# An expert layer whose hidden sum and output sum start from values that ScalarE writes into PSUM

## The diff under test

Within a round the sum over in heads no longer begins on VectorE for head 0 (`SEED`): ScalarE writes the gated row of that head for round r + 1 into `hid_ps`, and x W_in is then added onto it. Its gather and its dot product move a round ahead. The residual is written by ScalarE into `out_ps`, and hidden W_out is added onto it; one matmul at the start of the block primes that bank. ScalarE scales one out head (`SCALED`), which becomes the base of VectorE's out sum, so six out sums are left there, and five in sums. TensorE's matmuls with W_out wait for each half of the turned activations by itself. In round 0 the gates come before the similarities on ScalarE, and in the later rounds VectorE's maximum of the third chunk comes behind the in sums. The attention block is built with `no_gpsimd_drain=True`, and GpSimd waits there for the kept statistics. The core of the diff:

```diff
...
-        block = ctx.enter_context(nc.Block())
+        block = ctx.enter_context(nc.Block(no_gpsimd_drain=True))
...
             pool.wait_ge(fold_stored, 16 * SETS)
+            pool.wait_ge(stats_kept, 2 * B)
...
     RING = early.RING
-    FREE_OUT = 3
-    VE_HEADS, PE_HEADS = early.VE_HEADS, early.PE_HEADS
+    SEED, VE_HEADS, PE_HEADS = early.VE_HEADS[0], early.VE_HEADS[1:], early.PE_HEADS
...
     VE_OUT = tuple(h for h in range(HEADS) if h not in PE_OUT)
+    SCALED, SUM_OUT = VE_OUT[0], VE_OUT[1:]
+    FREE_OUT = len(SUM_OUT) - 4
...
+        def product_at(r, h):
+
+            first = PE_HEADS if r == 0 else (SEED, *PE_HEADS)
+            return r * HEADS + [*first, *([SEED] if r == 0 else []), *VE_HEADS].index(h) + 1
+
+        def summed_in(r, i):
+
+            return r * len(VE_HEADS) + i + 2
+
...
+            def gather_in(r, odd, h):
+                nc.gpsimd.indirect_dma_start(
+                    in_rows[:, place_in(h, odd), :], None, rows_in,
+                    bass.IndirectOffsetOnAxis(rows_now[:, r % RING, h:h + 1], 0)).then_inc(
+                        in_loaded[place_in(h, odd)], 16)
+
...
                     else:
-                        wait(pool, in_b_used, (r - 1) * len(VE_HEADS) + n - len(PE_HEADS) + 1)
-                    nc.gpsimd.indirect_dma_start(
-                        in_rows[:, place_in(h, odd), :], None, rows_in,
-                        bass.IndirectOffsetOnAxis(rows_now[:, r % RING, h:h + 1], 0)).then_inc(
-                            in_loaded[place_in(h, odd)], 16)
+                        wait(pool, in_b_used, summed_in(r - 1, n - len(PE_HEADS)))
+                    gather_in(r, odd, h)
...
                     pick(r + 1)
-                for n, h in enumerate((*PE_OUT, *VE_OUT)):
+                    pool.wait_ge(hid_seeded, r)
+                    pool.wait_ge(picked, r + 2)
+                    gather_in(r + 1, 1 - odd, SEED)
+                for h in (*PE_OUT, SCALED, *SUM_OUT):
...
                         wait(pool, out_filled, r)
+                    elif h == SCALED:
+                        wait(pool, out_scaled, r)
                     else:
-                        wait(pool, out_b_used, (r - 1) * len(VE_OUT) + n - len(PE_OUT) + 1)
+                        wait(pool, out_b_used, (r - 1) * len(SUM_OUT) + SUM_OUT.index(h) + 1)
...
                     pick(1)
+                    pool.wait_ge(in_b_used, 1)
+                    pool.wait_ge(picked, 2)
+                    gather_in(1, 1, SEED)
...
                 pe.wait_ge(kept, r + 1)
-                wait(pe, in_b_used, (r - 1) * len(VE_HEADS) + 1)
+                wait(pe, hid_seeded, r)
...
                                                w_in[:, k, n * BANK:(n + 1) * BANK],
-                                               start=(k == 0), stop=False, skip_group_check=True)
+                                               start=(r == 0 and k == 0), stop=False, skip_group_check=True)
...
             def dense_out(r):
-                pe.wait_ge(ht_emptied, len(h_bank) * (r + 1))
-                wait(pe, res_ready, r)
+                pe.wait_ge(out_seeded, r + 1)
...
                 for k in range(KF):
-                    nc.tensor.matmul(out_ps[:], hid_t[:, k, :], w_out[:, k, :], start=(k == 0), stop=False,
+                    if k % PER == 0:
+                        pe.wait_ge(ht_emptied, len(h_bank) * r + k // PER + 1)
+                    nc.tensor.matmul(out_ps[:], hid_t[:, k, :], w_out[:, k, :], start=False, stop=False,
...
             dense_in(0)
+            nc.tensor.matmul(out_ps[:], ident[:], w_in[:, 0, 0:D], start=True, stop=True,
+                             skip_group_check=True).then_inc(out_primed, 1)
...
                 act.wait_ge(picked, r + 1)
-                for n, h in enumerate(PE_HEADS):
-                    gate_in(r, n, h)
-                act.wait_ge(lin_gated, r * HEADS + len(PE_HEADS))
+                for h in PE_HEADS:
+                    gate_in(r, h)
+                act.wait_ge(lin_gated, product_at(r, PE_HEADS[-1]))
...
             def gates_in(r):
-                wait(act, in_b_used, r * len(VE_HEADS))
-                for n, h in enumerate(VE_HEADS):
-                    gate_in(r, len(PE_HEADS) + n, h)
+                wait(act, in_b_used, summed_in(r - 1, len(VE_HEADS) - 1) if r > 0 else 0)
+                for h in VE_HEADS if r > 0 else (SEED, *VE_HEADS):
+                    gate_in(r, h)
+
+            def seed_hidden(r):
+
+                gate_in(r, SEED)
+                act.wait_ge(in_b_used, summed_in(r - 1, 0) if r > 1 else 1)
+                act.wait_ge(lin_gated, product_at(r, SEED))
+                nc.scalar.activation(hid_ps[:], in_b[:, SEED, :], ACT.Copy,
+                                     scale=lin[:, SEED:SEED + 1]).then_inc(hid_seeded, 1)
             def gates_out(r):
-                for n, h in enumerate(VE_OUT):
-                    gate_out(r, len(PE_OUT) + n, h)
+                for h in (SCALED, *SUM_OUT):
+                    gate_out(r, len(PE_OUT) + h, h)
+                    if h == SCALED:
+                        wait(act, out_b_used, (r - 1) * len(SUM_OUT) + 1 if r > 0 else 0)
+                        act.wait_ge(lout_gated, r * HEADS + len(PE_OUT) + 1)
+                        nc.scalar.activation(scaled[:], out_b[:, SCALED, :], ACT.Copy,
+                                             scale=lout[:, SCALED:SCALED + 1]).then_inc(out_scaled, 1)
             def hidden(r):
-                act.wait_ge(in_b_used, (r + 1) * len(VE_HEADS))
+                act.wait_ge(in_b_used, summed_in(r, len(VE_HEADS) - 1))
...
             def residual(r, slot):
                 act.wait_ge(xn_loaded[slot], 16 * filled(r, slot))
-                wait(act, out_b_used, (r - 1) * (HEADS - len(PE_OUT)) + 1 if r > 0 else 0)
+                act.wait_ge(out_primed, 1)
+                wait(act, res_ready, r)
...
                 mean, deviation = (kept_stats[:, r // TT, r % TT, i:i + 1] for i in range(2))
-                nc.scalar.activation(x_res[:], xn[:, slot, :], ACT.Identity, bias=mean,
-                                     scale=deviation).then_inc(xres_made, 1)
+                nc.scalar.activation(out_ps[:], xn[:, slot, :], ACT.Identity, bias=mean,
+                                     scale=deviation).then_inc(out_seeded, 1)
             def diagonals_out(r):
                 wait(act, out_filled, r)
-                wait(act, out_b_used, r * len(VE_OUT))
+                wait(act, out_b_used, r * len(SUM_OUT))
...
             def step(r, slot):
+                if r == 0:
+                    gates_in(r)
...
                     similarities(r + 2, range(0, 2))
+                if r == 0:
+                    seed_hidden(1)
...
                     diagonals(r)
-                if r == 0:
-                    gates_in(r)
...
                     gates_in(r)
+                    if not nothing_after(r, 1):
+                        seed_hidden(r + 1)
...
+            def product_seed(r, slot):
+                dve.wait_ge(xn_loaded[slot], 16 * filled(r, slot))
+                dve.wait_ge(lin_gated, product_at(r - 1, SEED))
+                product_in(r, slot, SEED)
+
             def products_in(r, slot):
...
                 wait(dve, lin_gated, r * HEADS)
-                for h in (*PE_HEADS, *VE_HEADS):
+                for h in (*PE_HEADS, *VE_HEADS) if r > 0 else (*PE_HEADS, SEED, *VE_HEADS):
                     product_in(r, slot, h)
+                if r > 0 and not nothing_after(r, 1):
+                    product_seed(r + 1, (slot + 1) % RING)
...
             def sum_in(r, h):
-                if h == VE_HEADS[0]:
+                first = h == (SEED if r == 0 else VE_HEADS[0])
+                if first:
...
                 else:
-                    dve.wait_ge(in_b_used, r * len(VE_HEADS) + h)
+                    dve.wait_ge(in_b_used, summed_in(r, VE_HEADS.index(h)) - 1)
                 nc.vector.scalar_tensor_tensor(out=hid[:], in0=in_b[:, h, :], scalar=lin[:, h:h + 1],
-                                               in1=hid_ps[:] if h == VE_HEADS[0] else hid[:],
+                                               in1=hid_ps[:] if first else hid[:],
...
             def sum_out(r, h):
-                in_bank = h >= FREE_OUT and (h - FREE_OUT) % 2 == 0
+                i = SUM_OUT.index(h)
+                in_bank = i >= FREE_OUT and (i - FREE_OUT) % 2 == 0
                 dve.wait_ge(lout_gated, r * HEADS + len(PE_OUT) + h + 1)
-                if h == 0:
-                    dve.wait_ge(xres_made, r + 1)
+                if i == 0:
+                    dve.wait_ge(out_scaled, r + 1)
...
                         dve.wait_ge(x3_stored, 16 * (ROUNDS // TT))
-                elif h == FREE_OUT:
+                elif i == FREE_OUT:
                     dve.wait_ge(out_filled, r + 1)
-                elif h < FREE_OUT:
-                    dve.wait_ge(out_b_used, r * len(VE_OUT) + h)
+                elif i < FREE_OUT:
```

(39 more changed lines are left out.)

## The program it belongs to

```python
scores, pk = lax.top_k(all_scores, 1)            # one expert of 8192 for each token and head
A_in, B_in, A_out, B_out = in_a[indices], in_b[indices], out_a[indices], out_b[indices]
gate = relu(scores)
hidden = x @ W_in.T                                              # 512 -> 1024
lin = einsum('bnd,bnhkd->bnhk', x, A_in) * gate
hidden = gelu(hidden + einsum('bnhk,bnhkd->bnd', lin, B_in))
out = hidden @ W_out.T                                           # 1024 -> 512
lout = einsum('bnd,bnhkd->bnhk', hidden, A_out) * gate
out = out + einsum('bnhk,bnhkd->bnd', lout, B_out)               # x + out is the result
```

## Where the time went without the edit

| what | us |
|---|---|
| time, median of 3 (lowest to highest) | 2529.19 (2523.79 to 2531.36) |
| the profiled execution, its time and its span | 2526.88, 2524.8 |
| busy: PE / DVE / ACT / POOL | 2377.8 / 2022.1 / 1245.3 / 1259.0 |
| DMA queue of the gathers (software_dynamic) | 438.34 MB, 45.6% of 16 engines |
| one gather from issue to landing, 1600 to 2200 us, median: out rows / in rows | 9.0 / 12.6 |
| in one round of the timeline: GpSimd's pick ends; VectorE's eighth in product starts | 1911.02; 1922.82 |

### One profiled run, no edit

The page is one execution under the profiler, slowest core; times in us unless marked ns, Lnnn a source line. Parts: engine busy times, 40 slices in busy tenths (PEclk is TensorE's granted clock), DMA queues, the critical chain, the costliest instruction groups (busy, mean ns, idle before and its releaser), DMA issues. The chain is left out here.

```text
span 2524.8 us, 41365 instructions
## 1 busy us (share of the span) xinstructions
PE 2377.8 (94%) x12820; PEld 1323.0 (52%) x12820; DVE 2022.1 (80%) x5701; ACT 1245.3 (49%) x3124; POOL 1259.0 (50%) x1718
## 2 busy tenths in 40 slices
PE   7889999999999999999989799999999999999985
PEld 4456666665666665665655344444444444444432
DVE  4466777677766777667764499999999999999998
ACT  2266676666666776667666133333333333333332
POOL 1133333333333333333332367777777777777772
PEclk9999999999999999999999999999999999999998
DMA  3144555455454555445457789999999999999996
GB/s 113 45 129 129 149 154 160 123 142 164 137 154 123 149 159 159 124 141 161 135 162 248 266 334 395 393 386 387 389 389 383 393 397 389 388 387 389 386 378 273
DMA packets 292745, 622.49 MB, mean 247 GB/s; under 512 B 162352, under 2 KB 163376, under 8 KB 292528
## 3 DMA queue, kind: packets, MB, share of 16 engines
q0 software_dynamic: 83968, 438.34, 45.6%
q1 hardware_dynamic: 173760, 80.84, 12.1%
q10 hardware_dynamic: 34800, 100.68, 11.8%
HBM read 577.80 MB, written 142.61 MB: 285 GB/s over the span
## 5 line engine op out<-in xcount | busy, mean ns | idle before, releaser
L1061 ACT ACTIVATE in_rows<-scores,nmx 128x512 f32<-128x512 f32 x512 | 373.1, 729 | 116.7 <-DVE nmx L1252 113.2
L1602 PE MATMUL l_bank<-fold,xn_tf 128*128 128x512 f32 x960 | 421.6, 593 | 0.0
L1067 ACT COPY in_rows<-t_bank 128x512 f32<-128x512 f32 x512 | 298.8, 584 | 217.1 <-PE t_bank L718 216.2
L625 POOL TENSOR_TENSOR added<-mask_add,band 128x136 f32<-128x136 f32 (+1 forms) x512 | 246.8, 484 | 258.1 <-DVE nmx L1252 256.8
L1568 POOL DMA_INDIRECT in_rows<-rows_in,rows_now x248 | 296.1, 1194 | 147.2 <-DVE hid L1841 81.0
L1579 POOL DMA_INDIRECT out_rows<-rows_out,rows_now x256 | 266.4, 1041 | 136.6 <-PE out_ps L1648 54.7
L718 PE MATMUL t_bank<-ident,in_rows 128*128 128x128 f32 x2048 | 319.1, 281 | 9.8 <-ACT in_rows L1034 5.1
L718 PEld LDWEIGHTS t_bank<-ident,in_rows 128*128 128x128 f32 x2048 | 237.3, 143 | 170.9 <-issue 101.4
L686 PE MATMUL a_bank<-fold 128*128 128x256 f32 (+1 forms) x1024 | 302.8, 440 | 16.4 <-ACT fold L982 6.9
L1602 PEld LDWEIGHTS l_bank<-fold,xn_tf 128*128 128x128 f32 x960 | 182.7, 190 | 229.3 <-issue 229.3
L1850 DVE CUSTOM_DVE_ANT_0 out_rows<-out_rows,hid 128x1024 f32<-128x1024 f32 x256 | 299.7, 1216 | 2.4 <-ACT hid L1727 2.4
(11 more groups left out here) (217 smaller groups left out, 4145.6 us busy)
## 6 DMA issues: line engine op xcount, KB each, us to landing
rows_in<-in_in_b_dram ACTq DMA_DIRECT2D x16, 2048.0 KB, 8.5
rows_out<-in_out_a_dram ACTq DMA_DIRECT2D x16, 2048.0 KB, 8.9
rows_in<-in_in_a_dram ACTq DMA_DIRECT2D x16, 1024.0 KB, 8.3
rows_out<-in_out_b_dram ACTq DMA_DIRECT2D x16, 1024.0 KB, 5.6
rel_scratch<-rel_pad SPq DMA_DIRECT2D x16, 640.0 KB, 3.2
band<-rel_scratch SPq DMA_DIRECT2D x512, 20.0 KB, 2.6
prob_scratch<-in_rows SPq DMA_DIRECT2D x512, 20.0 KB, 2.0
near<-prob_scratch SPq DMA_DIRECT2D x64, 156.1 KB, 3.2
```

What stands on the lines that cost most here:

```text
L625: nc.gpsimd.tensor_tensor(added[:, s % 2, lo:hi], mask[:, lo:hi], band[:, group % 2, g, lo - first:hi - first], ALU.add).then_inc(added_re ...
L1061: nc.scalar.activation(prob_tile(s % PSLOTS), scores[:, s % 2, :], ACT.Exp, bias=nmx[:, s:s + 1], scale=-1.0, accum_out=lsum[:, s:s + 1]). ...
L1067: nc.scalar.copy(prob_t[:, n // HPT % 2, n % HPT, :, :].rearrange("p k q -> p (k q)"), bank[:]).then_inc(t_emptied, 1)
L1602: ins = nc.tensor.matmul(l_bank[c % 2][:], xn_t[:, k, :], fold[:, k, c * BANK:(c + 1) * BANK], start=(k == 0), stop=(k == KD - 1))
```

## Measured

Change in run time: -0.89%.

The changed kernel took 2504.59 us (median of 4, 2503.44 to 2506.63); the kernel before took 2526.49 us beside it (median of 4). That is 21.9 us less. The ratio is 0.9911, with an interval of 0.9898 to 0.9925, that is 19 to 26 us less.

What follows compares the result with a forecast made beforehand. TensorE was taken to set the pace in the full rounds, with VectorE close behind. The terms 9.6 + 4.5 + 3.5 - 1, about 16.5 us less, led to 2513 us, with a range of 2505 to 2523 us.

Steps and rivals of the forecast that it cites:

- the wait for the turned activations: Full rounds: TensorE's wait for the second half, 9.6 us over 30 rounds, should vanish if each half is awaited by itself.
- the second term: Between the blocks: without GpSimd's drain, half of TensorE's 7.04 us idle time comes back, 3.5 us; barrier and new code stay.
- almost nothing: Full rounds: taking about 1.28 us of hidden sum and 0.76 us of output sum from VectorE alone buys almost nothing.
- The link that was feared: Full rounds: next x W_in waits for ScalarE's seed, expected by some 1928.7, before TensorE comes at 1929.36; fits narrowly.
- that term of 4.5 us: Last two rounds: removed VectorE sums, about 2 us each, and an earlier W_out start give 4.5 us.
- A seed that comes late: Most rounds: a late seed-row gather stalls VectorE, costing a net 0.4 us in each of 30 rounds, about 2541 us.
- the priming matmul: The added priming matmul costs about 1 us, subtracted from the gains.

## Review

### Why the prediction was right in kind and too small

The direction and the ground held: TensorE sets the pace of the full rounds, and what counts there is its own idle time, not the sums taken from VectorE. What failed is the sizes of the terms, above all of the largest one: the wait for the turned activations was put at 9.6 us and gave 13.8. The time, 2504.59 us, lies 0.4 us under the range of 2505 to 2523. A fall of 16.2 us was forecast; measured were 21.9 us. The forecast started from 2529.19 us and the kernel before took 2526.49 in the comparison, so of the 8.4 us between 2513 and 2504.59 some 2.7 lie in that start and 5.7 in the terms. This split is rough: beside kernels with single parts of the change the kernel before took 2529.05 us.

**The main cause: TensorE's joint wait for the turned activations.** TensorE turns the hidden activations in two halves, ScalarE copies each to SBUF, and the matmuls with W_out waited for both. Waiting for each half by itself, put alone into the kernel before, gave 13.8 us (2515.23 us against 2529.05, ratio 0.9943, 0.9931 to 0.9956; in the traces rounds 0 to 29 became 12.3 us shorter), and the same full round of 33.28 us as the whole change, from 33.71. That the wait was the lever was right; its size was not. The forecast took the idle time of the wait's row, 9.6 us over 30 rounds, 0.32 each; the round became shorter by 0.43. The row shows only the part in which TensorE had nothing modelled as running. Without the joint wait the first matmul with W_out starts 0.51 us behind the start of the transposes of x, which are shown as 0.60 long; with it, 0.90 behind. So 0.09 us of overlap went with the 0.30 us of idle time, and 0.03 more in the matmuls behind. The Trainium skill, "TensorE: Matmul & The Clock Gate", section "Step-by-step: what each phase is for", says that the end of one matmul overlaps the beginning of the next, and that one standing alone cannot hide it; the trace is in line with it, by the 0.09 us, as far as modelled ends can tell.

**GpSimd's drain was the second term, and was guessed at half the gap.** TensorE rested 7.04 us between the blocks; 3.5 us of gain were put down, because a barrier and new code would stay. With the drain left out and nothing else taken away, the rest was 0.91 us and the time fell by 5.8 us (2523.28 us, ratio 0.9976, 0.9967 to 0.9986, that is 3.5 to 8.3 us), so 0.91 us is all that stays. The trace before gave a hint: GpSimd stood 13.32 us behind its last instruction, which had ended 6.1 us before TensorE's. It was a hint and no more, since GpSimd stands 7.17 us there without the drain too. A clock term was not in the sum at all: after the 7.04 us of rest the first x W_in took 9.32 us at a mean granted clock of 0.76, after 0.91 us it took 7.10 at 1.00. Read in two parts, the clock of that stretch is 0.50 up to 1433.70 us and 1.00 behind, so the 0.76 is a mean over both levels, 1.2 and 2.4 GHz. The Trainium skill, the same page, section "What's actually happening", names these two states, the lower one after idle time; the trace agrees, with the 0.50 behind the 7.04 us.

**Moving sums to ScalarE brought next to nothing by itself.** This was called "almost nothing" for the full rounds, and is: with the drain and the joint wait put back, the changed kernel took 2526.95 us against 2529.05 (ratio 0.9996, 0.9987 to 1.0005), with rounds of 33.77 us. The link that was feared, the seed (ScalarE's write of one gated head into `hid_ps`, onto which x W_in is added), fits in the full rounds with 0.73 us to spare. The gain of the moves is at the end, where VectorE is the busiest engine (62.35 of the last 75 us before): the last stretch, from round 29's gated out head, fell from 74.16 to 70.52 us by the moves alone and to 68.53 in the whole change, so that term of 4.5 us was about 1 us too small there. Kernels without the moves took 74.16, 75.00 and 75.53 us for it.

**One loss was missed.** A seed that comes late was the way in which the forecast could fail, for every round. It happened in round 0, where the seed's gather stands behind eight others and VectorE's first sum: TensorE waits 2.35 us, then runs x W_in at a mean clock of 0.80 in 8.80 us in place of 7.03, and this stretch of the round, 32.85 us before, took 36.71. Only the priming matmul, 1 us, had been put down for round 0, and it took 0.85. The loss works against the error of the other terms and hides behind it.

The three parts (the split wait, no drain, the moves), timed one by one, are -13.8, -5.8 and -2.1 us (the last within its uncertainty); together -21.7, close to the -21.9 of the whole. Against the 2529.05 us of the kernel before that stood beside the parts the whole would be -24.5, so they add up to within some 3 us. In part they do so because two differences offset each other: in round 0 the whole change lost 3.86 us where the single edits together lost 0.8, and at the end it gained 5.63 where the moves alone gained 3.64.

### What to carry to other kernels

Before work is taken off an engine, read which wait the busiest engine still has: here a semaphore count, split in two, gave most of the gain (13.8 of 21.9 us), and the moves to ScalarE gave none in the full rounds by themselves (33.77 us a round against 33.71). Read the price of such a wait from start to start across it, against the same passage without it, not from the idle time alone. At a border of blocks read how long the engine that ended last rests, here TensorE for 7.04 us. Then take out what another engine may still be doing there, one thing at a time: without GpSimd's drain 0.91 us was left, and the slower clock behind the rest went with it.

### What the runs showed of the hardware that was not expected

With the drain behind eight indirect gathers GpSimd stood 13.32, 12.40 and 11.59 us between the blocks in the three traces of kernels that have it; TensorE rested 7.04, 6.12 and 5.31 us. Without it GpSimd stood 7.17 us and TensorE rested 0.91 in both traces. A single wait of TensorE of 2.35 us was followed by matmuls at a mean granted clock of 0.80, the rest of 0.91 us by matmuls at 1.00. ScalarE wrote 128x1024 values into PSUM in 1.12 us; the residual's 128x512 values, by the same operation, took it 0.79 us into PSUM and 0.82 into SBUF.
